# A fused band-attention and ternary feed-forward layer: every engine's order written out call by call, narrower band reads, loads between stage transfers on one queue

## What was changed

The loops on all five engines are replaced by an explicit sequence of calls, in which statistics and their aggregation, maximum and subtraction, sums and reciprocals, and the two halves of a band are calls of their own. All loads of weights go on SyncE's queue: `wl` and `alpha` first, then the first tiles, `wt` in quarters between tiles; `wt` gets a buffer of its own. The stage has 2 slots in place of 3 and only the places that no tile writes are zeroed; the band is read in four pieces of 32 tokens by 64 source rows, and the rest of the band buffer (3 slots for 4) is cleared once in SBUF. The two kinds of row transposes get a PSUM tile each, and the two halves of a band share one. The second normalization takes its offset from `alpha` negated once.

```diff
 BROW = 128 * H
-SROW = BROW + H
-BOFF = 34 * H
-BREAD = 32 * H
-NSTG = 3
-
-
-LB = 4
-LX = LB + 1
-L2 = LB + 2
-LF = LB + 3
-NI = NT + LF
+BWIN = 64 * H
+SROW = BWIN + H
+BOFF = 2 * H
+NSTG = 2
 
 NX1 = 7
-NBN = 4
-NXT2 = 4
-XAHEAD = 3
+NBN = 3
+NXT2 = 3
+NSM = 4
+EPITCH = H
...
-    zero = al("zero", [128, SROW // 2], BF16)
+    zero = al("zero", [128, SROW - F], BF16)
+    wtf = al("wtf", [128, NC8 * C], F32)
+    bn_at = (nc.sbuf_base + 31) // 32 * 32
     bn = al("bn", [128, NBN * BROW], BF16)
+    bnz = nc.alloc_sbuf_tensor_at("bnz", [128, NBN * BROW // 2], F32, offset=bn_at)
...
-    ps_t = nc.alloc_psum_tensor("ps_t", [128, C], BF16)
+    ps_t1 = nc.alloc_psum_tensor("ps_t1", [128, C], BF16)
+    ps_t2 = nc.alloc_psum_tensor("ps_t2", [128, C], BF16)
     ps_wp = nc.alloc_psum_tensor("ps_wp", [128, 512], F32)
-    ps_bt = [nc.alloc_psum_tensor(f"ps_bt{i}", [128, 1024], BF16) for i in range(2)]
+    ps_bt = nc.alloc_psum_tensor("ps_bt", [128, 1024], BF16)
     ps_pa = nc.alloc_psum_tensor("ps_pa", [128, C], F32)
     ps_ff = [nc.alloc_psum_tensor(f"ps_ff{i}", [128, 512], F32) for i in range(2)]
...
+        def load_wl(q):
+            sync.dma_start(wlf[:, 2 * q * F:2 * (q + 1) * F],
+                           wl_d[:, 2 * q * F:2 * (q + 1) * F]).then_inc(s_wl[q], 16)
+
+        def load_wt(q):
+            sync.dma_start(wtf[:, 2 * q * C:2 * (q + 1) * C],
+                           wt_d[:, 2 * q * C:2 * (q + 1) * C]).then_inc(s_wt[q], 16)
+
+        def load_alpha():
+            sync.dma_start(alphab[:], bass.AP(alpha_d, 0, [[0, 128], [1, 1]])).then_inc(s_al_ld, 16)
+
+        def load_bias():
+            sync.dma_start(biasb[:], bass.AP(bias_d, 0, [[0, 128], [1, C]])).then_inc(s_ba_ld, 16)
+
+        def clear_stage():
+
+            sync.wait_ge(s_zb, 1)
+            sync.dma_start(bass.AP(stage_d, BOFF + F, [[NSTG * SROW, 128], [SROW, NSTG], [1, SROW - F]]),
+                           bass.AP(zero, 0, [[SROW - F, 128], [0, NSTG], [1, SROW - F]])).then_inc(s_zd, 16)
+            sync.dma_start(bass.AP(stage_d, 0, [[BOFF, 1], [1, BOFF]]), zero[0:1, 0:BOFF]).then_inc(s_zd, 16)
...
             if i == 0:
-                sync.wait_ge(s_zd, 16)
+                sync.wait_ge(s_zd, 32)
             if i >= NSTG:
                 j = i - NSTG
-                sync.wait_ge(s_rd[j % NBN], 32 * (j // NBN + 1))
+                sync.wait_ge(s_rd[j % NBN], 64 * (j // NBN + 1))
             sync.dma_start(bass.AP(stage_d, (i % NSTG) * 128 * SROW + BOFF, [[SROW, 128], [1, F]]),
                            wn[:, (i % 2) * F:(i % 2 + 1) * F]).then_inc(s_sw[i % 4], 16)
 
         def stage_read(i):
             sync.wait_ge(s_sw[i % 4], 16 * (i // 4 + 1))
+            if i == 0:
+                sync.wait_ge(s_zb, 2)
             if i >= NBN:
                 sync.wait_ge(s_bt, 2 * (i - NBN) + 2)
-            o = (i % NBN) * BROW
-            for hf in range(2):
-                sync.dma_start(bn[64 * hf:64 * hf + 64, o + BREAD:o + BROW],
-                               bass.AP(stage_d, ((i % NSTG) * 128 + hf * 64) * SROW + BREAD,
-                                       [[BROW, 64], [1, BROW - BREAD]])).then_inc(s_rd[i % NBN], 16)
+            for j in range(4):
+                at = (i % NBN) * BROW + 32 * (j % 2 + 1) * H
+                sync.dma_start(bn[32 * j:32 * j + 32, at:at + BWIN],
+                               bass.AP(stage_d, ((i % NSTG) * 128 + 32 * j) * SROW,
+                                       [[BWIN, 32], [1, BWIN]])).then_inc(s_rd[i % NBN], 16)
...
-        half_shift(0)
-        for n in range(NI):
-            if n + 1 < NT:
-                half_shift(n + 1)
-            if n == 0:
-                sync.dma_start(biasb[:], bass.AP(bias_d, 0, [[0, 128], [1, C]])).then_inc(s_ba_ld, 16)
-                sync.dma_start(alphab[:], bass.AP(alpha_d, 0, [[0, 128], [1, 1]])).then_inc(s_al_ld, 16)
-            if 0 <= n - 1 < NT:
-                stage_write(n - 1)
-            if 0 <= n - 2 < NT:
-                stage_read(n - 2)
-            if n + XAHEAD < NT:
-                if n + XAHEAD == 8:
-                    sync.wait_ge(s_tern, NC8)
-                load_x(n + XAHEAD)
-            if 0 <= n - LF < NT:
-                store(n - LF)
+        load_halo(); load_wl(0); load_wl(1); load_alpha(); load_wl(2); load_wl(3); load_x(0); load_x(1)
+        clear_stage(); load_wt(0); load_x(2); half_shift(0); half_shift(1); load_wt(1); load_x(3)
+        load_wt(2); half_shift(2); load_x(4); load_wt(3); load_bias(); stage_write(0); half_shift(3)
+        stage_write(1); load_x(5); stage_read(0); half_shift(4); stage_read(1); load_x(6); stage_write(2)
+        stage_write(3); half_shift(5); stage_read(2); load_x(7); stage_read(3); half_shift(6)
+        stage_write(4); load_x(8); stage_read(4); stage_write(5); half_shift(7); load_x(9); stage_read(5)
+        half_shift(8); load_x(10); stage_write(6); half_shift(9); stage_read(6); load_x(11); stage_write(7)
+        store(0); stage_read(7); half_shift(10); load_x(12); store(1); stage_write(8); half_shift(11)
+        load_x(13); stage_read(8); store(2); stage_write(9); half_shift(12); load_x(14); stage_read(9)
+        half_shift(13); store(3); stage_write(10); load_x(15); stage_read(10); stage_write(11); store(4)
+        half_shift(14); stage_read(11); stage_write(12); store(5); half_shift(15); stage_read(12)
+        stage_write(13); stage_read(13); store(6); stage_write(14); store(7); stage_read(14); store(8)
+        stage_write(15); store(9); stage_read(15); store(10); store(11); store(12); store(13); store(14)
+        store(15)
...
-            gpsimd.drain()
-            gpsimd.tensor_scalar(nm2[:, i:i + 1], mv2[:, 2 * i:2 * i + 1], rs2[:, i:i + 1], -1.0,
-                                 ALU.mult, ALU.mult).then_inc(s_ln2, 1)
+            gpsimd.tensor_scalar(nm2[:, i:i + 1], mv2[:, 2 * i:2 * i + 1], rp2[:, i:i + 1],
+                                 nalpha[:, 0:1], ALU.mult, ALU.mult).then_inc(s_ln2, 1)
...
-        ln1(0)
-        gpsimd.drain()
-        ln1(1)
-        for b in range(NBN):
-            gpsimd.memset(bn[:, b * BROW:b * BROW + BREAD], 0.0)
-        ln1(2)
-        gpsimd.drain().then_inc(s_zb, 1)
-        for n in range(NI):
-            if n == 0:
-                gpsimd.wait_ge(s_al_ld, 16)
-            if 0 <= n - LX < NT:
-                ln2(n - LX)
-            if 0 <= n - 1 < NT:
-                weights_mul(n - 1)
-            if 0 <= n - L2 < NT:
-                bias_add(n - L2)
-            if n + 2 < NT:
-                ln1(n + 3)
+        def clear_bands():
+            gpsimd.memset(bnz[:], 0.0)
+            gpsimd.drain().then_inc(s_zb, 1)
+
+        def negate_alpha():
+            gpsimd.wait_ge(s_al_ld, 16)
+            gpsimd.tensor_scalar(nalpha[:], alphab[:], -1.0, None, ALU.mult)
+            gpsimd.drain()
+
+        clear_bands(); ln1(0); negate_alpha(); ln1(1); ln1(2); ln1(3); weights_mul(0); ln1(4)
+        weights_mul(1); ln1(5); weights_mul(2); ln1(6); weights_mul(3); ln1(7); weights_mul(4); ln1(8)
+        weights_mul(5); ln2(0); ln1(9); bias_add(0); ln2(1); weights_mul(6); ln1(10); bias_add(1); ln2(2)
...
-        stats1(0)
-        stats1(1)
-        for q in range(0, NC8, 2):
+        def cast(q):
             vector.wait_ge(s_wl[q // 2], 16)
             vector.tensor_copy(wlb[:, q * F:(q + 1) * F], wlf[:, q * F:(q + 1) * F]).then_inc(s_cast, 1)
-        stats1(2)
-        for n in range(NI):
-            if 0 <= n - LX < NT:
-                residual(n - LX)
...
+        stats1(0); aggr1(0); cast(0); cast(2); cast(4); cast(6); stats1(1); aggr1(1); stats1(2); aggr1(2)
+        abs_sum(0); stats1(3); aggr1(3); row_max(0); less_max(0); row_sums(0); abs_sum(2); stats1(4)
+        row_max(1); reciprocals(0); less_max(1); aggr1(4); abs_sum(4); row_sums(1); reciprocals(1)
+        row_max(2); stats1(5); less_max(2); aggr1(5); row_sums(2); abs_sum(6); reciprocals(2); abs_total()
+        row_max(3); delta(); less_max(3); ternary(0); stats1(6); row_sums(3); aggr1(6); reciprocals(3)
+        ternary(1); row_max(4); ternary(2); less_max(4); stats1(7); ternary(3); aggr1(7); row_sums(4)
+        ternary(4); row_max(5); residual(0); less_max(5); reciprocals(4); stats1(8); row_sums(5); aggr1(8)
+        reciprocals(5); ternary(5); stats2(0); row_max(6); residual(1); aggr2(0); stats1(9); less_max(6)
+        aggr1(9); ternary(6); ternary(7); stats2(1); row_sums(6); residual(2); aggr2(1); stats1(10)
+        row_max(7); reciprocals(6); less_max(7); aggr1(10); stats2(2); residual(3); aggr2(2); row_sums(7)
...
+        def evac_band(i, g):
+            scalar.wait_ge(s_bt, 2 * i + g + 1)
+            if i >= 2 and g == 0:
+                scalar.wait_ge(s_ag, i - 1)
+            o = (i % 2) * BROW + g * 1024
+            scalar.copy(bts[:, o:o + 1024], ps_bt[:]).then_inc(s_ge, 1)
...
+        cast(1); cast(3); norm_halo(); cast(5); cast(7); norm1(0); norm1(1); evac_t1(0); abs_sum(1)
```

(200 more changed lines are left out.)

85 lines of the change are left out of this document (43 added, 42 removed).

## What the kernel has to compute

```python
# x: (4, 4096, 1024) f32; w_lin: (16 heads * 31 taps, 1024); weight: (1024, 1024)
x = x + attn(layernorm(x), w_lin)
x = x + ffn(layernorm(x), weight, alpha, bias)

def attn(x, w_lin):                     # H = 16 heads, K = 31 taps, R = 64
    w = softmax(einsum('btc,fc->btf', x, w_lin).reshape(B, T, 16, 31), axis=-1)
    # out[t, h] = sum over k of w[t, h, k] * x[t + k - 30, h]   (31 earlier tokens and itself)
    we = band matrix: we[t, s] = w[t, s - t + 30] where 0 <= s - t + 30 < 31, else 0
    return einsum('bhts,bhsr->bhtr', we, x_heads)

def ffn(x, weight, alpha, bias):
    delta = 0.7 * mean(abs(weight))
    w_t = where(weight > delta, 1, where(weight < -delta, -1, 0))
    return einsum('bsd,od->bso', x, w_t * alpha) + bias
```

## Where the time went without the edit

| what | value |
|---|---|
| time, median of 3 runs | 215.7 us (215.04 to 215.85) |
| profiled execution: its own time, span of the slowest core | 215.48 us, 213.9 us |
| TensorE busy | 139.3 us (65%) |
| VectorE busy | 143.2 us (67%) |
| ScalarE busy | 124.0 us (58%) |
| GpSimd busy | 103.6 us (48%) |
| one copy of half a band out of PSUM (ScalarE, 32 of them) | 1006 ns |
| one issue of a load, SyncE | about 0.5 us |

### One profiled run, no edit

The page is one execution under the profiler, slowest core; times in us unless marked ns, Lnnn a source line. Parts: engine busy times, 40 slices in busy tenths (PEclk is TensorE's granted clock), DMA queues, the critical chain, the costliest instruction groups (busy, mean ns, idle before and its releaser), DMA issues.

```text
span 213.9 us, 4494 instructions; the slowest of 8 cores (211.6 to 213.9 us)
## 1 busy us (share of the span) xinstructions
PE 139.3 (65%) x1395; PEld 82.2 (38%) x1410; DVE 143.2 (67%) x229; ACT 124.0 (58%) x134; POOL 103.6 (48%) x161
## 2 busy tenths in 40 slices
PE   0012560016271563767699899899998999999982
PEld 0011210011220251544456556555655566666440
DVE  2143540092718769985989999998989979666722
ACT  0443500082547578476868769779687687776430
POOL 5151000142123520447668577596584676865670
PEclk9999999999999995899999999999999999999999
DMA  5999999546627161276666577799775544852234
GB/s 173 250 331 305 277 294 298 145 84 198 138 65 179 39 168 41 49 168 163 166 139 236 170 233 282 130 250 283 116 284 173 142 106 147 203 171 101 98 129 169
DMA packets 14248, 37.93 MB, mean 177 GB/s; under 512 B 2096, under 2 KB 4144, under 8 KB 13712
## 3 DMA queue, kind: packets, MB, share of 16 engines
q1 hardware_dynamic: 13072, 31.41, 52.1%
q10 hardware_dynamic: 1152, 6.23, 10.6%
HBM read 21.56 MB, written 12.01 MB: 157 GB/s over the span
## 4 chain that ended last, share of the span: by engine, by line
DVE 28%; PE 23%; DMA 18%; issue 13%; ACT 7%; POOLq 3%; POOL 3%; SPq 1%; ACTq 1%; DVEq 1%
PE ps_ff L583 11%; DMA alphab<-alpha 8%; DMA wlf<-wl 7%; PE ps_wp L528 6%; DVE xs L338 5%; DMA xs<-x 3%; DVE st L342 3%; DVE st L331 3%; DVE sums L364 3%; PE ps_bt L542 3%; DVE st L332 3%; DVE st L343 3%; DVE mx L352 3%; ACT wtern L501 2%; DVE wtern L414 2%
## 5 line engine op out<-in xcount | busy, mean ns | idle before, releaser
L583 PE MATMUL ps_ff<-wtern,xn2T 128*128 128x512 bf16 x241 | 56.9, 379 | 1.5 <-issue 0.7
L528 PE MATMUL ps_wp<-wlb,xnT 128*128 128x496 bf16 x128 | 39.0, 461 | 23.7 <-ACT xnT L438 23.7
L431 ACT ACTIVATE xn<-xs,nm,rs 128x1024 bf16<-128x1024 f32 x16 | 19.9, 1242 | 33.8 <-POOL nm L269 33.8
L453 ACT COPY bts<-ps_bt 128x1024 bf16<-128x1024 bf16 x32 | 30.6, 1006 | 14.3 <-PE ps_bt L542 14.3
L299 POOL TENSOR_TENSOR xs<-xs,biasb 128x1024 f32<-128x1024 f32 x16 | 37.8, 2363 | 0.0
L583 PEld LDWEIGHTS ps_ff<-wtern,xn2T 128*128 128x128 bf16 x256 | 23.5, 98 | 23.8 <-issue 0.6
L516 PE MATMUL ps_t<-ident,xn 128*128 128x128 bf16 x128 | 11.9, 248 | 29.7 <-ACT xn L431 29.2
L528 PEld LDWEIGHTS ps_wp<-wlb,xnT 128*128 128x128 bf16 x128 | 14.0, 113 | 43.4 <-issue 34.5
L373 DVE TENSOR_TENSOR xs<-ps_ff,xs 128x512 f32<-128x512 f32 x32 | 22.1, 691 | 12.3 <-PE ps_ff L583 9.2
L265 POOL TENSOR_SCALAR ve<-mv 128x1 f32<-128x1 f32 (+1 forms) x17 | 4.1, 239 | 49.9 <-DVE mv L334 29.3
L289 POOL TENSOR_TENSOR wn<-ex,recs 128x496 bf16<-128x496 f32 x16 | 19.8, 1237 | 8.0 <-DVE recs L368 8.0
(11 more groups left out here) (45 smaller groups left out, 207.6 us busy)
## 6 DMA issues: line engine op xcount, KB each, us to landing
xs<-x SPq DMA_DIRECT2D x16, 512.0 KB, 5.9
out<-xs SPq DMA_DIRECT2D x16, 512.0 KB, 5.0
bn<-stage SPq DMA_DIRECT2D x32, 192.0 KB, 4.2
xs<-wt ACTq DMA_DIRECT2D x4, 1024.0 KB, 25.9
xhs<-xn SPq DMA_DIRECT2D x31, 128.0 KB, 3.8
wlf<-wl ACTq DMA_DIRECT2D x4, 496.0 KB, 10.7
stage<-wn SPq DMA_DIRECT2D x16, 124.0 KB, 2.1
stage<-zero SPq DMA_DIRECT2D x1, 1548.0 KB, 36.4
```

Of the source, the lines that this page charges most:

```text
L431: scalar.activation(slot(xn, i, NX1, C), xs_t(i), ACT.Identity, bias=nm1[:, i + 1:i + 2], scale=rs1[:, i + 1:i + 2]).then_inc(s_n1, 1)
L453: scalar.copy(bts[:, o:o + 1024], ps_bt[g][:]).then_inc(s_ge, 1)
L528: mm = tensor.matmul(ps_wp[:, 0:F], xnT[:, o + cc * 128:o + (cc + 1) * 128], wlb[:, cc * F:(cc + 1) * F], start=(cc == 0), stop=(cc == NC8 ...
L583: mm = tensor.matmul(ps_ff[hf][:], xn2T[:, o + cc * 128:o + (cc + 1) * 128], wtern[:, cc * C + 512 * hf:cc * C + 512 * hf + 512], start=(c ...
```

## A guess before measuring

DMA transfers were taken to bound the start, VectorE and TensorE the later stage; first residual at 50 us plus 129.4 us kept, plus 1.6 us beyond the span, gave 181 us; predicted 180 us, range 171 to 191.

## Timing with the edit

Change in run time: -11.4%.

The changed kernel takes 191.06 us (median; 189.77 to 192.44), against 215.71 us before: a ratio of 0.886, with a 95% interval of 0.880 to 0.893. The profiled execution took 189.77 us, with a span of 188.2 us on its slowest core.

What follows compares the result with a forecast made beforehand.

Steps and rivals of the forecast that it cites:

- The steady stage gains little.: Later stage: VectorE and TensorE, both about 93% busy, keep their work; first residual to end stays 129.4 us.
- The way to be slower: Shared PSUM tile exposes two 1.0 us copies per tile, period 10.3 us, 217 us in all; slower had chance 0.03.
- Alpha is loaded early, so its wait goes.: First stage: alpha's load, queued behind other transfers, has 16.55 us on the chain; loaded early, that wait goes.
- the first residual at 50 us: Start: 9.2 MB at 270 GB/s, 34 us plus 2, then ternary passes; first residual at 50 us instead of 84.55.
- the sum of 181 us: First residual at 50 us plus 129.4 us kept ends at about 179; with 1.6 us beyond the span, 181.

## Afterwards

### Why the forecast had the direction right and the size too large

**The outcome and its main cause.** The kernel became 24.7 us faster (215.7 to 191.06 us). Two causes of nearly equal size make it up, and both act mostly in the first 90 us. One is the order of calls on the engines: with the loops and the old PSUM layout but all the new transfers and buffers the kernel took 205.2 us, so the written-out orders with their PSUM layout are worth the last 14.2 us. The other is the order of the first transfers: with these alone put back (the weights on ScalarE's queue again) the kernel took 203.0 us, so they are worth 11.9 us. The two add up to 26.1 us, a little more than the whole. Seen from the other end they agree: the first of these kernels took 0.953 and the second 0.940 of the time before, and the product, 0.895, is close to the 0.886 of both together. The small zeros, the narrow band reads and the own buffer for the feed-forward weights were in both kernels; no run measured them alone, and no gain of theirs shows in these sums.

The first residual (VectorE's addition of the first tile's attention output) came at 84.5 us of the span before and at 63.9 after. TensorE had done the same work by then, 26.3 and 26.9 us, so 20.6 of the 25.7 us by which the span shrank lie ahead of it.

**What the orders do.** In the loops, passes over the feed-forward weights stand on ScalarE ahead of the copy of the transposed tile that the next projection needs. With the loops, two band tiles and the new transfers, four sign passes of the ternary weights ran first, then the copy (start, duration):

```profile
57.80 4.25 ACT L519 ACTIVATE wtern<-wtf,dlt 128x1024 bf16<-128x1024 f32 x4
61.96 0.99 ACT L467 COPY xnT<-ps_t 128x1024 bf16<-128x1024 bf16 x1
```

TensorE waited 6.8 us for this copy, 16.2 us for the three copies that stand behind blocks of passes over these weights, and 23.6 us for all of them (23.7 us before the change). The written-out order has a block of four sign passes too, but behind the copy:

```profile
48.62 0.99 ACT L470 COPY xnT<-ps_t 128x1024 bf16<-128x1024 bf16 x1
49.51 4.27 ACT L522 ACTIVATE wtern<-wtf,dlt 128x1024 bf16<-128x1024 f32 x4
```

VectorE's passes are spread, mostly one by one, between the steps of the tiles. The waits for this copy fall to 4.6 us. A part of that comes back as waits for other things: all waits of TensorE in the first 92 us were 53.8 us with the loops and are 43.2 us after the change. This is read from the traces; no run moved these passes alone. What TensorE waited for in the first 92 us after the change (total us, times, longest):

```profile
PE ps_t L553 <- ACT xn L463: 28.9, 4, 21.0
PE ps_wp L565 <- DVE lg L380: 5.3, 4, 1.7
PE ps_wp L565 <- ACT xnT L470: 4.6, 3, 2.8
PE ps_t L553 <- ACT xnT L470: 1.5, 1, 1.5
PE ps_t L603 <- ACT xn L491: 1.1, 1, 1.1
PE ps_bt L577 <- ACT bts L485: 1.0, 2, 0.8
PE ps_pa L593 <- ACT bts L485: 0.8, 1, 0.8
```

Most of what is left is the 21.0 us until the first tile is loaded and normalized.

**"The steady stage gains little."** Right in size, wrong in how. The forecast took VectorE and TensorE as equal limits at 93% and kept 129.4 us from the first residual to the end; it took 124.3. After 92 us TensorE waited 0.4 us for another engine until the tail, so that stage now runs at TensorE's own speed; in the kernel before, VectorE's residual additions stood on the chain there.

**The way to be slower: one PSUM tile for both halves of a band, to 217 us.** As a mechanism this is real, and it is what the orders had to overcome. In the loops, the layout with one tile in place of two costs 225.8 - 205.2 = 20.6 us and makes the kernel slower than before. The forecast exposed two copies in each token tile, a tile every 10.3 us; the trace shows one, a wait of 1.3 us and a tile every 9.25 us in place of 8.27. Written out, the order puts other work of TensorE between the two halves, and TensorE waits 1.0 us for these copies in the whole run. The Trainium skill, page "PSUM — Partial Sum Buffer", section "PSUM bank collisions raise a hardware error", says that two engines must not touch one bank in the same quadrant at the same time. The kernel hands the tile over whole by a semaphore (transposes again at 108.61 us, 0.13 us after a copy that ended at 108.48), so no run here shows a collision.

**"Alpha is loaded early, so its wait goes."** It went, but it was worth little by itself: the kernel before with only alpha moved ahead took 214.8 us, 0.5% less than before in the same comparison, and its first residual stayed at 84.2 us. On its chain the load of a tile, 20.70 us from 25.47 us, took the place of alpha's load of 16.55 us from 25.15 us. A long piece on the chain is an upper bound of what its removal can give.

**The step that failed: the first residual at 50 us, from the bytes of the weights.** It came at 63.9 us, and 13.9 us too late less the 5.1 us that the rest was shorter is the miss of 8.8 us against the sum of 181 us (the profiled execution took 189.8); the median, 191.06, stands just past the upper end of 191. The forecast made the loads (9.2 MB at 270 GB/s, landed at 36 us) and then the ternary weights (14 us more) the gate, so early data was to bring the whole gain at the start, and the order of calls nothing there. The runs show otherwise. With all the new transfers and buffers, but the loops, the first residual moved only from 84.5 to 76.0 us; the written-out orders brought the rest, to 63.9.

The loads were later than forecast: the sum left out six half shifts of 128 KB ahead of the last quarter, about 3 us at its own rate; the first 20 us moved 233 GB/s; and the last quarter, issued at 28.94 us, landed at about 42. But these weights account for 1.4 us at most: when they were issued without the queue's waits for the first normalized tiles, no engine waited for the last three quarters any more, and the first residual moved from 63.9 to 62.5 us, the time from 191.06 to 190.23.

What holds the first residual up is the serial chain of the first tiles on the engines. The first aggregation stands behind the sixth projection in TensorE's new order, and each projection needs the one PSUM tile that VectorE must have read (maximum and subtraction) and a tile that ScalarE must have normalized and copied. TensorE's first projections after the change (start, duration, idle before):

```profile
29.56 3.45 PE L565 MATMUL ps_wp<-wlb,xnT 128*128 128x496 bf16 x8 [1.71 <-DVE lg L380]
...
35.09 1.83 PE L565 MATMUL ps_wp<-wlb,xnT 128*128 128x496 bf16 x8 [1.63 <-DVE lg L380]
...
42.60 3.46 PE L565 MATMUL ps_wp<-wlb,xnT 128*128 128x496 bf16 x8 [1.41 <-DVE lg L380]
```

The first started at 24.3 us, 3.3 us after the first normalized tile reached TensorE, and the sixth at 59.4. Between the starts lie 5.2, 5.5, 7.5, 7.3 and 9.5 us. In the first gaps TensorE waited for VectorE's subtraction; in the last three it waited mostly for ScalarE, 3.25 and 3.12 us for a normalized tile and 2.85 us for a copy. Five of the six projections took 3.4 to 3.5 us, twice the 1.67 us of the steady stage. The chain also began late: at the forecast's rate the first tile and what stands ahead of it (2.7 MB) end at 12 us, and it landed at 16.4. How much of the 13.9 us is due to these slow products, to the order and to this start, no run separates.

That the direction came out right is no luck, since most of the gain lies where the forecast put it, ahead of the first residual. But about half of it has a cause that the forecast left out.

### What to carry to other kernels

Before a wait on the chain is counted as gain, ask what ends next on the same engine. Here alpha's 16.55 us were worth about 1 us, and early data in an unchanged order of calls only about 10 us; by the trace, the engine that makes the next tile's operand was busy with other work first. When an order is written out by hand, put side work behind the step that the main chain needs next, and other work between two uses of one buffer: with a single PSUM tile for the band TensorE waited 1.3 us in each token tile in one order, and 1.0 us in the whole run in another. To forecast a start, follow the serial chain of the first few tiles in the new order, at the durations that the start of the kernel before shows, and not only the bytes.

### What the runs showed of the hardware that was not expected

- TensorE's projection of eight 496-column products took 3.45 us at 29.56 us, 1.83 us at 35.09 us and 3.46 us again at 42.60 us. Before the last, TensorE had stood idle for 3.25 us (to 40.17 us), and the granted clock, 1.00 up to 38 us, was 0.50 from 40 to 46 us, the lower of its levels of 1.2 and 2.4 GHz; from 40 to 60 us it was 0.67 on average. In the steady stage the same projection took 1.67 us at 1.00. The rows read 1.00 for the projection of 3.45 us at 29.56 us too, so they do not account for its duration.
- A load of 0.5 KB (alpha, one value to 128 partitions) took 8.4 us to land though it was the fourth transfer of the queue; why, no run separated.
- SyncE took mostly 0.3 to 0.6 us for each transfer that it issued, the four reads of a band 1.7 to 1.9 us. With nine issues for each tile no piece of SyncE stands on the chain after 92 us.
- Small steps of GpSimd ended when VectorE's ternary passes did. A step that took 0.22 us at 58.49 us, beside a sum of VectorE's, took 1.29 us beside a ternary pass:

```profile
51.96 1.22 DVE L425 SCALAR_TENSOR_TENSOR wtern<-wtf,dlt,wtern 128x1024 bf16<-128x1024 f32 x1
51.97 1.29 POOL L277 TENSOR_SCALAR ve<-mv 128x1 f32<-128x1 f32 x1 [4.94 <-DVE mv L354]
```

The same happened at 54.14, 59.60, 68.18 and 74.40 us, and again with the half shifts moved behind the loads. The steps at 51.97 and 54.14 us (1.24 us) stand on the chain: ScalarE stood idle for 1.70 us until the second ended, and only then normalized the tile that the sixth projection needs. So passes that are spread between the steps of the tiles have a price as well.
